# Two mixture-of-experts layers: expert products on fp16 halves, a shared down product, and later stores

**Profile.** How to read it: one execution, slowest core, us unless ns; L and a number is a source line. 1 busy time by engine, 2 the same in 40 slices (tenths; PEclk the granted TensorE clock), 3 DMA queues, 4 the chain that set the end, 5 groups by cost and what they waited for, 6 DMA issues and landing times. The chain is left out here.

```text
span 1464.5 us, 29197 instructions
## 1 busy us (share of the span) xinstructions
PE 1271.5 (87%) x8628; PEld 744.5 (51%) x8629; DVE 1021.3 (70%) x3000; ACT 770.3 (53%) x1879; POOL 261.3 (18%) x267
## 2 busy tenths in 40 slices
PE   5598699999894748988888999999999999999997
PEld 4377377777663512356665444444444444444445
DVE  5734366666565898956665788888888888888843
ACT  4354244444452614644444566666566666556664
POOL 0077100000477047600000101110011111011130
PEclk9899799999997956999999999999999999999999
DMA  9611111111112002311111000000000000000001
GB/s 322 273 49 51 42 47 43 45 45 41 37 52 65 1 27 80 107 41 56 53 53 44 14 2 9 9 9 4 7 9 9 9 9 7 3 8 9 9 23 58
DMA packets 65048, 65.06 MB, mean 44 GB/s; under 512 B 11222, under 2 KB 56982, under 8 KB 64598
## 3 DMA queue, kind: packets, MB, share of 16 engines
q1 hardware_dynamic: 54428, 37.68, 8.5%
q0 software_dynamic: 10528, 26.23, 5.5%
HBM read 34.38 MB, written 29.23 MB: 43 GB/s over the span
## 5 line engine op out<-in xcount | busy, mean ns | idle before, releaser
L1257 ACT ACTIVATE arena<-PS 128x384 f32<-128x384 f32 (+3 forms) x768 | 345.8, 492 | 215.2 <-PE PS L1137 195.4
L1133 PE MATMUL PS<-arena 128*128 128x384 f16 (+3 forms) x768 | 254.4, 332 | 7.8 <-ACT arena L1257 6.5
L1113 PE MATMUL PS<-arena 128*128 128x512 f16 (+3 forms) x768 | 231.8, 337 | 32.5 <-DVE arena L1323 16.5
L1134 PE MATMUL PS<-arena 66*128 66x384 f16 (+3 forms) x768 | 253.7, 331 | 0.0
L475 PE MATMUL PS<-weights,xeT 128*128 x710 | 189.5, 398 | 30.5 <-issue 13.6
L324 POOL DMA_INDIRECT gat<-slots_out,slot x64 | 60.4, 944 | 746.4 <-DVE X L930 539.2
L1343 DVE TENSOR_REDUCE maxima<-PS 128x1 f32<-128x512 f32 x256 | 160.1, 682 | 9.7 <-PE PS L1113 9.7
L1154 PE MATMUL PS<-arena 128*32 128x512 f32 (+3 forms) x1536 | 163.7, 498 | 0.4 <-ACT arena L1257 0.4
L313 POOL DMA_INDIRECT slots_in<-XN,slot x128 | 127.9, 999 | 122.8 <-DVE slot L798 77.2
L1133 PEld LDWEIGHTS PS<-arena 128*128 128x128 f16 x768 | 74.7, 97 | 144.6 <-ACT arena L1257 84.0
L1113 PEld LDWEIGHTS PS<-arena 128*128 128x128 f16 x768 | 74.4, 98 | 140.2 <-DVE maxima L1343 36.6
(11 more groups left out here) (174 smaller groups left out, 1881.3 us busy)
## 6 DMA issues: line engine op xcount, KB each, us to landing
slots_in<-gat POOLq DMA_DIRECT2D x2, 4608.0 KB, 30.1
xe<-slots_in SPq DMA_DIRECT2D x142, 64.0 KB, 1.8
slots_out<-ye SPq DMA_DIRECT2D x142, 64.0 KB, 1.6
arena<-in_w SPq DMA_DIRECT2D x8, 544.0 KB, 3.7
weights<-in_w_in SPq DMA_DIRECT2D x1, 3264.0 KB
arena<-in_b_in SPq DMA_DIRECT2D x1, 3264.0 KB
X<-in_x SPq DMA_DIRECT2D x4, 512.0 KB, 6.2
slots_in<-XN,slot POOLq DMA_INDIRECT x128, 2.2
```

The source lines that it names most:

```text
L1113: fill(u, lambda: pe.matmul(PS[:, bank, 0:width], lt_hl[:, k, h, i * P:(i + 1) * P], lat_hi[:, bass.ds(b * SEQ + c * 512, width)], start=T ...
L1133: pe.matmul(where, lat_hi[:, keys], lt_hl[:, k, h, queries], start=True, stop=False)
L1134: mm = pe.matmul(where, lat_lo[0:RANK + 2, keys], lt_hm[0:RANK + 2, k, h, queries], start=False, stop=(lo > 0))
L1257: act.activation(prob1[j % 2][:, h, lo:lo + width], PS[:, e % 3, 0:width], ACT.Exp, scale=RANK ** -0.5).then_inc(exp1_done, 1)
```

**Timings so far.**

- median of 3 runs: 1465.63 us (1464.91 to 1467.93)
- profiled execution, its own time: 1466.31 us
- its span in the trace: 1464.5 us
- TensorE busy over the span: 1271.5 us (87%)
- VectorE / ScalarE / GpSimd busy: 1021.3 (70%) / 770.3 (53%) / 261.3 (18%) us
- layer-0 up products, first to last start: 159.8 to 368.2 us
- layer-1 up products, first to last start: 626.1 to 802.5 us
- layer-1 VectorE 128x128 subtraction from PSUM (L891), mean: 291 ns

**Computes.**

```python
def ffn0(x, gate_w, gate_b, up_w, up_b, gp_w, gp_b, down_w, down_b):   # F = 408
    scores = softmax(x @ gate_w.T + gate_b)
    top_w, top_idx = top_k(scores, 2); top_w /= top_w.sum(-1) + 1e-20
    # for each expert e, weighted by its share of each row:
    h = silu((x @ gp_w[e].T + gp_b[e]) * (x @ up_w[e].T + up_b[e]))
    y += w[:, None] * (h @ down_w[e].T + down_b[e])
def ffn1(x, Wg, W1, W2, W3):                                           # H = 352
    h = silu(x @ W1[e].T) * (x @ W3[e].T)                              # top-2 as above, no biases
    y += w[:, None] * (h @ W2[e].T)
xn = layernorm(x); x = x + attention0(xn) + ffn0(xn)
xn = layernorm(x); x = x + attention1(xn) + ffn1(xn)
```

**Patch.** Both layers now use fp16 halves. The normalised rows are written as high part and rest next to each other (`XH`, the rest by a new VectorE subtraction in the projection), scattered and loaded so, and transposed as two fp16 halves. The layer-0 weights are loaded in eight rounds into two staging buffers and split by ScalarE and VectorE during the first 16 turns of attention 0 (turns 2 to 9), which are unrolled. The down weights lie as high and rest side by side, so that one product of 256 columns makes high-high and high-rest, and one of 128 columns adds rest-high; ScalarE copies one half of the result out and VectorE adds the two. The layer-0 down bias is a row of ones and an added weight row. The layer-0 product of gate and up goes from VectorE to GpSimd. Layer-0 hidden work comes one turn later; the tile's transposition comes first in the turn; the hidden transposes use two banks (5, 7), the down product one (6). SyncE issues the store of tile j-5 (layer 0) or j-4 (layer 1) behind the load of j+4, instead of j-2. The layer-1 hidden copies are one instruction over 384 columns, in place of two.

```diff
 def moe_sp:
+            behind = 5 if l == 0 else 4
             def step(j, k):
                 if not (isinstance(j, int) and j >= NTILE - 4):
                     load(j + 4, k)
-                if not known_below(j, 2):
-                    store(j - 2, k % 2)
+                if not known_below(j, behind):
+                    store(j - behind, (k + behind) % 2)
+        def round_hi_act(act, l, r):
+            ...
+            act.activation(hi, whole, ACT.Copy).then_inc(weights_hi[l], 1)
+        def round_lo_dve(dve, l, r):
+            ...
+            dve.tensor_tensor(lo, whole, hi, ALU.subtract).then_inc(weights_split[l], 1)
+        def moe_pool(pool):
+            ...
+                pool.tensor_tensor(pre[:, k, :], both[:, k, 0, :], both[:, k, 1, :], ALU.mult).then_inc(s["pre_ready"], 1)
 def moe_pe:
-                pe.transpose(PS[:, 4, 0:P], xe[:, k, :], ident[:]).then_inc(s["xe_t"], 1)
+                for i in range(2):
+                    mm = pe.transpose(PS[:, 4, 64 * i:64 * i + 64].bitcast(F16), xe16[:, k, i, :], identh[:])
+                mm.then_inc(s["xe_t"], 1)
-                for x, w in [(None, None)] if l == 0 else PARTS:
+                for x, w in PARTS:
                     for c in range(2):
...
-                terms = [(c, x, w) for c in range(len(chunks)) for x, w in ([(0, 0)] if l == 0 else PARTS)]
...
+                bank = PS[:, 6, 0:2 * D]
+                for c, m in enumerate(chunks):
+                    with_bias = m + 1 if l == 0 and c == 0 else m
+                    pe.matmul(bank, hidT[0:with_bias, k, 0, c, :], w_dn_parts[l][0:with_bias, bass.ds(e, 1), c, :],
+                              start=(c == 0), stop=False)
+                    mm = pe.matmul(bank[:, D:2 * D], hidT[0:m, k, 1, c, :], w_dn_parts[l][0:m, bass.ds(e, 1), c, 0:D],
+                                   start=False, stop=(c == len(chunks) - 1))
+            late_by = 1 if l == 0 else 0
             def step(j, load):
+                if not last:
+                    turn_in(j + 2, (load + 2) % 4)
                 if not (last and j == NTILE - 1):
                     up(j + 1, 1 - k)
-                if not last:
-                    turn_in(j + 2, (load + 2) % 4)
-                turn_hidden(j, k)
-                if not known_below(j, 1):
-                    down(j - 1, 1 - k)
+                if not known_below(j, late_by):
+                    turn_hidden(j - late_by, (k + late_by) % 2)
+                if not known_below(j, late_by + 1):
+                    down(j - late_by - 1, (k + late_by + 1) % 2)
 def moe_act:
+            def copy_small(j, k):
+                ...
+                act.activation(ye_lo[:, k, :], PS[:, 6, D:2 * D], ACT.Copy).then_inc(s["ye_part"], 1)
+            def step0(j, k):
+                copy_small(j - 3, 1 - k); copy_xeT(j + 2, k); silu(j, k); copy_hidT(j - 1, 1 - k)
+            def step1(j, k):
+                copy_small(j - 2, k); silu(j + 1, 1 - k); copy_hidT(j, k)
 def moe_dve:
+            def step0(j, k):
+                sum_down(j - 3, 1 - k); biased(j + 1, 1 - k); rest_of_hidden(j - 1, 1 - k)
+            def step1(j, k):
+                copy_xeT(j + 2, k); sum_down(j - 2, k); product(j + 1, 1 - k); rest_of_hidden(j, k)
 def proj_dve:
+            def rest_of_row(n, k):
+                dve.wait_ge(s["xn_ready"], n + 1)
+                dve.tensor_tensor(XH[:, bass.ds(n, 1), D:2 * D], xn_fixed[:, k, :].unsqueeze(1), XH[:, bass.ds(n, 1), 0:D],
+                                  ALU.subtract).then_inc(s["xn_rest"], 1)
```

More of the change, by code:

```diff
@@ L104, in two_layers @@
         XN = sb("XN", [P, NT, D])
+        XH = XN[:].rearrange("p n d -> p (n d)").bitcast(F16).rearrange("p (n d) -> p n d", n=NT)
         ident = sb("ident", [P, P])
@@ L122, in two_layers @@
         expert_of = [sb("expert_of%d" % l, [P, NTABLE], I32) for l in range(2)]
[L124 to L131, removed]
+        W_IN, W_DN = [NE * 2 * F0, NE * 2 * F1], [NE * len(CH0) * D, NE * len(CH1) * D]
+        weights = sb("weights", [P, W_IN[0] + W_DN[0]])
+        halves = weights[:].bitcast(F16)
+        w_in_parts = [[halves[:, i * W_IN[l]:(i + 1) * W_IN[l]].rearrange("p (e f) -> p e f", e=NE) for i in range(2)]
+                      for l in range(2)]
+        w_dn_parts = [halves[:, 2 * W_IN[l]:2 * (W_IN[l] + W_DN[l])].rearrange("p (e c x) -> p e c x", e=NE, x=2 * D)
+                      for l in range(2)]
         xe = sb("xe", [P, 4, D])
+        xe16 = xe[:].rearrange("p k d -> p (k d)").bitcast(F16).rearrange("p (k i d) -> p k i d", k=4, i=2)
         xeT = sb("xeT", [P, 2, P])
-        xeT_parts = xeT[:].rearrange("p k t -> p (k t)").bitcast(F16).rearrange("p (k i t) -> p k i t", k=2, i=2)
+        xeT16 = xeT[:].rearrange("p k t -> p (k t)").bitcast(F16).rearrange("p (k c) -> p k c", k=2)
+        xeT_parts = xeT16.rearrange("p k (i t) -> p k i t", i=2)
         ye = sb("ye", [P, 2, D])
         gat = sb("gat", [P, 4, D])
-        zeros = gat[:].rearrange("p a b -> p (a b)")
+        zeros = gat[:].rearrange("p a b -> p (a b)").bitcast(F16)
         ARENA = 30400
@@ L162, in two_layers, with experts_buffers @@
         routing = [routing_buffers()]
-        at[0] = work
[L165 to L172, removed]
+        HID = [F0, len(CH1) * P]
+        def experts_buffers(l, chunks):
+            pre = carve(2 * (F0, F1)[l]).rearrange("p (k f) -> p k f", k=2)
+            hid = carve(2 * HID[l]).rearrange("p (k f) -> p k f", k=2)
+            hidT = carve(2 * chunks * P, F16).rearrange("p (k i c t) -> p k i c t", k=2, i=2, c=chunks)
+            return pre, hid, hidT, carve(2 * D).rearrange("p (k d) -> p k d", k=2)
+        at[0] = work
+        both = carve(2 * 2 * F0).rearrange("p (k c f) -> p k c f", k=2, c=2)
+        experts = [experts_buffers(0, len(CH0))]
+        after_experts0 = at[0]
         b_in = carve(NE * 2 * F0).rearrange("p (e f) -> p e f", e=NE)
[L174 to L180, removed]
         heads = carve(HEADS * RANK)[0:RANK, :].rearrange("p (h s) -> p h s", h=HEADS)
@@ L183, in two_layers @@
         head_mean = carve(RANK)[0:RANK, :]
+        ROUNDS = 8
+        staged = [[carve(4 * F0) for _ in range(2)]]
+        at[0] = after_experts0
+        gat0 = carve(8 * D).rearrange("p (i d) -> p i d", d=D)
         at[0] = 0
         y_fixed, yT, o_tmp = [carve(2 * 4 * P).rearrange("p (k i c) -> p k i c", k=2, i=4) for _ in range(3)]
-        ROUNDS, SHARE = 8, W1 // 8
         at[0] = 0
-        staged = [carve(SHARE) for _ in range(2)]
+        staged.append([carve(4 * F1) for _ in range(2)])
         at[0] = BATCH * SEQ
@@ L258, in two_layers @@
         W1_LOADS = 11
-        loaded_moe0 = S("loaded_moe0")
-        loaded_share = [S("loaded_share0"), S("loaded_share1")]
+        loaded_b0 = S("loaded_b0")
+        loaded_share = [[S("loaded_share%d_%d" % (l, k)) for k in range(2)] for l in range(2)]
         zeroed = [S("zeroed0"), S("zeroed1")]
-        weights_hi, weights_split, xe_rest, hid_rest = (S(n) for n in "weights_hi weights_split xe_rest hid_rest".split())
+        weights_hi = [S("weights_hi0"), S("weights_hi1")]
+        weights_split = [S("weights_split0"), S("weights_split1")]
+        ones_row = S("ones_row")
         names = ("stats mv var sd rstd xs_ready xn_ready xn_t xt_ready proj ev_act ev_dve route route_act "
                  "route_pe routed scattered xe_t xeT_ready up_done pre_ready hid_ready hid_t "
-                 "hidT_ready dn_done ye_ready gat_used half_sum both_ready").split()
+                 "hidT_ready hid_rest dn_done ye_part ye_ready gat_used half_sum both_ready xn_rest").split()
         L = [{n: S(n + str(l)) for n in names} for l in range(2)]
@@ L292, in step @@
                     load(j + 4, k)
-                if not known_below(j, 2):
-                    store(j - 2, k % 2)
+                if not known_below(j, behind):
+                    store(j - behind, (k + behind) % 2)
             for j in range(4):
                 load(j, j)
-            tile_loop(sp, 0, NTILE, step, unroll=8, tail=5, buffers=4)
-            for j in (NTILE - 2, NTILE - 1):
+            tile_loop(sp, 0, NTILE, step, unroll=8, peel=6, tail=9, buffers=4)
+            for j in range(NTILE - behind, NTILE):
@@ L299, in moe_sp, with round_of_weights @@
                 store(j, j % 2)
+        def round_of_weights(l, r):
+            width, chunks, rows = (F0, len(CH0), CH0[0] + 1) if l == 0 else (F1, len(CH1), P)
+            e = slice(2 * (r % 4), 2 * (r % 4) + 2)
+            if r < 4:
+                return (staged[l][r % 2][:, 0:4 * width].rearrange("p (e f) -> p e f", e=2),
+                        w_in_parts[l][0][:, e, :], w_in_parts[l][1][:, e, :])
+            flat = w_dn_parts[l][0:rows, e, :, :].rearrange("p e c x -> p (e c) x")
+            return (staged[l][r % 2][0:rows, 0:2 * chunks * D].rearrange("p (g d) -> p g d", d=D),
+                    flat[:, :, 0:D], flat[:, :, D:2 * D])
@@ new lines, in round_hi_act @@
```

(237 more changed lines are left out.)

58 lines of the change are left out of this document (17 added, 41 removed).

**After the run.** Run time went up by 2.8%.

The changed kernel takes 1506.2 us (1504.45 to 1509.37) against 1465.4 us before: a ratio of 1.0277, with a 95% interval of 1.0256 to 1.0298. It is 41 us slower. The profiled execution took 1506.79 us, its span is 1504.9 us.

What follows compares the result with a forecast made beforehand. The prediction took TensorE as the layer-0 expert stage's limit. Savings of 26 us (layer 0) and 16 us (layer 1), less costs of 9, 3 and 2 us, gave -28 us: 1438 us, 1420 to 1459 in 8 of 10 cases.

Steps and rivals of the forecast that it cites:

- Layer 0 saves 26 us by fp16 products in place of fp32: Layer-0 expert stage: fp16 products cut TensorE work by 0.5 to 0.55 us a tile; 0.37 counted, 26 us.
- The stalls that I expected here: Layer-0 expert stage: stalls like layer 1's should now show, so only 0.37 us a tile was counted.
- Layer 1 saves 16 us by six down products for nine and by fewer stalls: Layer-1 expert stage: fewer down products take off about 0.15 us, shorter stalls more; 0.23 us a tile, 16 us.
- The stalls that I thought the new order would shorten: Layer-1 expert stage: the earlier tile turn and one-instruction copies shorten some stalls, within the 0.23 us a tile counted.
- Remainders in the projections, the splitting and the drain cost 14 us: 64 extra VectorE remainders in two projections, 9 us; splitting layer-0 weights during attention, 3 us; deeper pipelines draining later, 2 us.
- A GpSimd product of 3.3 us would turn the sign: Layer-0 expert stage: at 3.3 us a tile it would add 23 us, total about 1487 us; slower given 0.10.

**Why the prediction was wrong.**

I had forecast 1438 us and a gain of 28 us; the change made the kernel 41 us slower. The main cause is the read of eight expert numbers into registers that TensorE's queue makes for every fourth tile, and VectorE's too in layer 0. With four tiles worked off ahead of the loop in place of two it begins 8 bytes past a multiple of 16 bytes, and takes 1.95 us in place of 0.59. With the table of expert numbers moved 8 bytes and all else of the change kept, the kernel took 1438.3 us and not 1506.2; with the same move in the kernel before, that took 1527.5 us and not 1464.7, its time beside these runs. The start of the read is worth 68 us in the one and 63 in the other. Layer 1, where TensorE's queue alone reads, holds 29 of the 68.

The spans between the first and last starts of the up products place the difference (us):

| stretch | before | changed | changed, table 8 bytes later |
|---|---|---|---|
| start to the first layer-0 up product | 159.8 | 166.5 | 167.1 |
| layer-0 up products | 208.4 | 222.2 | 180.9 |
| from there to the first of layer 1 | 257.9 | 263.6 | 264.3 |
| layer-1 up products | 176.4 | 193.3 | 164.2 |
| from there to the end | 662.0 | 659.3 | 660.5 |
| span | 1464.5 | 1504.9 | 1437.0 |

Point by point:

- **Layer 0 saves 26 us by fp16 products in place of fp32.** With the read mended it saves 27.5 us. Up took 1.20 us a tile (foretold 1.24) for 1.54 before. The stalls that I expected here are again mostly the reads: the sixteen stops before them take 14.1 us. In the kernel before, TensorE was idle for only 4.5 of 200 us, while sixteen reads of 0.59 us make 9.4 us: at least half of them ran beside its products.
- **Layer 1 saves 16 us by six down products for nine and by fewer stalls.** With the read mended it saves 12.2 us, and 10.4 of them go when the down products are split. The stalls that I thought the new order would shorten were mostly the read into registers, which it does not shorten; the prediction read the "short stalls" of layer 1 without asking what they were.
- **Remainders in the projections, the splitting and the drain cost 14 us.** With the read mended the stretches ahead of the two expert stages grew by 7.3 and 6.4 us, 13.7 together. In the first, 2.4 us had come by the first cast of the row slots (71.9 us for 69.5) and the rest behind it, where the weights are split; which part is the splitting's was not separated.
- **A GpSimd product of 3.3 us would turn the sign.** It takes 1.05 us, and GpSimd, busy 64.53 of 200 us, does not limit.
- **The step that failed** is one that the sum left out: it took every instruction outside the diff's lines to keep its time, and put nothing down for `peel=4`. The register read went from 0.59 to 1.95 us and made 68 us. The kernel before already held a warning, TensorE's stops of 1.0 and 1.5 us in turn in layer 1, one before every fourth tile of the loop. The profile puts one half down to "issue" and the other to VectorE (640 to 800 us):

```profile
PE PS L475 <- issue: 11.5, 9, 1.5
PE PS L475 <- DVE arena L859: 8.8, 9, 1.0
```

The queue's own instructions there show the read of 0.59 us, and the kernel's text shows that the peel sets its address.

The sum of the terms came within 1 us of the kernel with the read mended. That is in part luck: layer 1 gave 4 us less than counted, and layer 0 and the stretch to the end each 1.5 us more. Nor is it the kernel that was changed; the forecast for that one, and its range, failed.

The Trainium skill ("DMA: Bandwidth & Descriptors", section "Latency and other measured facts") gives about 600 ns as the floor of such a read. The trace has 594 ns for eight numbers from a multiple of 16 bytes, but 1.84 to 2.05 us from the other starts, which a floor alone would not lead one to expect, and 0.30 us for a single number, which is below it. The Trainium skill ("SBUF — State Buffer", section "Operand start alignment") says that an operand in SBUF must start at a multiple of its element size, and calls this a matter "about legality, not speed"; the runs here show what the speed can be.

**What to carry to other kernels.**

When a loop's peel (the turns worked off ahead of it), unroll or lead changes, look at what it does to the start addresses of reads into registers, and lay the table so that each multi-entry read begins at a multiple of 16 bytes; moving a table by 8 bytes was worth 68 us of 1506 here. A stop that the profile puts down to "issue" can be the queue's own work, as it was here: look up the queue's instructions in the view of the source line. Where fp16 parts share one operand, put their other operands side by side and make one wider product: splitting them again, for three more products a tile in one layer and two in the other, cost 19 us here.

**What the runs showed of the hardware.**

A stop costs more than its length. These are windows of the changed kernel before the slow read at 282.6 us, in it, after it, and later (length, then busy us of TensorE, its weight loads, VectorE, ScalarE and GpSimd, granted clock, DMA share, GB/s):

```profile
275.00:282.00 7.00, 7.00 (x65) 5.55 (x64) 5.84 (x10) 4.49 (x12) 3.16 (x3) 1.00 0.21 62
282.50:285.00 2.50, 0.19 (x3) 0.00 (x0) 0.96 (x2) 0.51 (x2) 1.04 (x1) 1.00 0.09 25
285.70:289.00 3.30, 3.30 (x16) 2.32 (x15) 1.28 (x3) 1.20 (x3) 0.44 (x1) 0.50 0.14 40
289.20:296.00 6.80, 6.80 (x62) 5.21 (x59) 5.12 (x9) 4.64 (x12) 2.51 (x3) 1.00 0.19 54
```

TensorE was fully busy, then idle for 2.4 us, and was granted 0.50, the 1.2 GHz level, for over 3 us when it began again; six up products took 1.90 us there and 1.20 later. Not every stop was followed so: of the fifteen between 196 and 374 us four, one of 2.40 us among them, had a turn (the work for one tile) of 2.37 us behind them, the time that it also takes with the table moved, and the other eleven had one of 3.3 to 4.0 us. The granted clock behind that one, from 311.7 to 315 us, was 1.00.

Over 200 to 350 us the granted clock is 0.91 in the changed kernel and 1.00 with the table moved, where stops of 0.7 to 1.1 us remain. A share of 9% of the 222 us of layer 0 is 20 us, and the stops shrank by 21.5 us: together nearly the 41.3 us by which the layer-0 stretch shortened. In layer 1 the clock over the stretch is 0.95 and 1.00, so 10 us of its 193, and the stops shrank from 37.6 to 16.5 us: 31 us, for the 29.1 by which it shortened. The clock's share of the 68 us is such an estimate; no run took the clock alone.

A read of eight numbers costs 0.59 to 0.60 us as the median on either queue from a multiple of 16 bytes, and from 8 or 12 bytes past one 1.93 to 2.05 us on TensorE's queue and 1.84 to 1.88 us as the median on VectorE's. A read of a single number takes 0.30 us as the median on TensorE's queue. I had expected no difference by the start.
